# A three-layer interaction network on one core: more matmuls on zeros at the start, the rounding of the second-layer weights moved up by one group, the third output stored in two parts

### What does this kernel compute?

```python
def _cin_layer(X0, Xi, W, b):
    H = W.shape[0]
    F0_, Fi = (X0.shape[1], Xi.shape[1])
    Wr = W.reshape(H, F0_, Fi)
    return jnp.einsum('hjk,bjd,bkd->bhd', Wr, X0, Xi) + b[None, :, None]
Xi, res = X0, []
for W, b in Ws:                       # W0: 128 x 39*39, W1 and W2: 128 x 39*128
    Xi = _cin_layer(X0, Xi, W, b)
    res.append(Xi.sum(axis=2))
return jnp.concatenate(res, axis=1)
```

### Which lines change?

The constant `WARM`, the number of matmuls on zeros ahead of the first step, goes from 5 to 8. ScalarE rounds the first piece of the second-layer weights after the rounding of group 3 of the first step (counted from 0) and so on, one group earlier than before; four pieces instead of three lie between the groups, and five instead of six behind the rounding of x1. The first 896 columns of the third output are stored as soon as they are ready, and the last 128 at the end, in place of all 1024 at the end.

```diff
-WARM, WARM_TAIL = 5, 6
+WARM, WARM_TAIL = 8, 6
...
+            done = BATCH - GROUP_B
+            sp.wait_ge(s_out2, NGROUPS - 1)
+            sp.dma_start(out[2][:, 0:done], out2[:, 0:done]).then_inc(s_store, 16)
             sp.wait_ge(s_last, 1)
             sp.dma_start(out[0], out0[:, :]).then_inc(s_store, 16)
             sp.wait_ge(s_out1, NGROUPS)
             sp.dma_start(out[1], out1[:, :]).then_inc(s_store, 16)
             sp.wait_ge(s_out2, NGROUPS)
-            sp.dma_start(out[2], out2[:, :]).then_inc(s_store, 16)
-            sp.wait_ge(s_store, 48)
+            sp.dma_start(out[2][:, done:BATCH], out2[:, done:BATCH]).then_inc(s_store, 16)
+            sp.wait_ge(s_store, 64)
...
-                if t >= 4:
-                    round_w1(t - 4)
+                if t >= 3:
+                    round_w1(t - 3)
             act.wait_ge(s_consts, 3 * 16)
-            round_w1(ZT - 4)
+            round_w1(ZT - 3)
             round_x1(0)
-            for q in range(ZT - 3, CHUNKS):
+            for q in range(ZT - 2, CHUNKS):
                 round_w1(q)
```

### What does the profiler show before the change?

One profiled execution on the slowest core, in us unless ns is written; L12 is line 12 of the kernel. 1 busy time (PEld: TensorE's weight loads), 2 busy tenths in 40 slices (PEclk: granted clock), 3 DMA queues, 4 the chain that ended last, 5 costly groups with the idle time before them and its releaser, 6 DMA issues.

```text
span 1176.2 us, 20545 instructions
## 1 busy us (share of the span) xinstructions
PE 1163.3 (99%) x5344; PEld 955.2 (81%) x5344; DVE 1010.1 (86%) x2986; ACT 913.9 (78%) x2975; POOL 915.2 (78%) x906
## 2 busy tenths in 40 slices
PE   7999999999999999999999999999999999999998
PEld 4888888888888888888888888888888888888887
DVE  6999996999879997899978999689996999969984
ACT  5888886888768887788867888588885888858873
POOL 4888885888868887688867888688885888858884
PEclk8999999999999999999999999999999999999999
DMA  8322221122221122221222211222211222202001
GB/s 315 145 87 87 87 86 37 53 87 87 87 81 28 67 87 87 84 74 26 78 87 84 87 60 36 81 87 84 87 48 43 87 86 85 87 4 87 7 1 54
DMA packets 33125, 89.73 MB, mean 76 GB/s; under 512 B 22128, under 2 KB 26480, under 8 KB 28784
## 3 DMA queue, kind: packets, MB, share of 16 engines
q1 hardware_dynamic: 32432, 87.91, 21.0%
q10 hardware_dynamic: 576, 0.53, 0.1%
HBM read 86.84 MB, written 1.57 MB: 75 GB/s over the span
## 4 chain that ended last, share of the span: by engine, by line
PE 98%; DVE 1%; DMA 1%; ACT 0%; issue 0%; SPq 0%; DVEq 0%; ACTq 0%
PE y L296 25%; PE y L294 25%; PE y L295 25%; PE third L345 6%; PE third L334 6%; PE x_ps L294 4%; PE x_ps L296 4%; PE x_ps L295 4%; DMA xa<-x_all 1%; PE x_ps L307 1%; DVE acc_d L548 0%; DVE z_l L516 0%; ACT z_h L403 0%; DVE z_h L516 0%; DVE x_l L522 0%
## 5 line engine op out<-in xcount | busy, mean ns | idle before, releaser
L656 POOL TENSOR_TENSOR acc_a<-acc_a,prod 128x512 f32<-128x512 f32 x508 | 659.0, 1297 | 184.3 <-ACT prod L433 147.6
L433 ACT ACTIVATE prod<-y,xn 128x128 f32<-128x128 f32 x2032 | 583.3, 374 | 188.4 <-PE y L296 171.2
L548 DVE SCALAR_TENSOR_TENSOR acc_d<-y,xn,acc_d 128x128 f32<-128x128 f32 x2192 | 619.2, 342 | 74.6 <-PE y L296 71.8
L294 PE MATMUL y<-w_h,x_h 128*128 128x512 f32 (+1 forms) x1280 | 531.6, 415 | 1.6 <-DVE x_l L522 1.6
L296 PE MATMUL y<-w_h,x_l 128*128 128x512 f32 (+1 forms) x1280 | 498.0, 389 | 0.0
L295 PE MATMUL y<-w_l,x_h 128*128 128x512 f32 (+1 forms) x1280 | 497.5, 389 | 0.0
L294 PEld LDWEIGHTS y<-w_h,x_h 128*128 128x128 f32 x1280 | 241.4, 189 | 57.0 <-DVE x_l L522 1.9
L295 PEld LDWEIGHTS y<-w_l,x_h 128*128 128x128 f32 x1280 | 241.9, 189 | 56.2
L296 PEld LDWEIGHTS y<-w_h,x_l 128*128 128x128 f32 x1280 | 240.9, 188 | 50.3
L433 ACT ACTIVATE acc_a<-y,xn 128x128 f32<-128x128 f32 x512 | 146.9, 375 | 38.9 <-PE y L296 34.1
L403 ACT ACTIVATE z_h<-z 128x512 fp32r<-128x512 f32 (+1 forms) x220 | 133.5, 607 | 9.3 <-DVE z L505 6.1
(11 more groups left out here) (46 smaller groups left out, 543.9 us busy)
## 6 DMA issues: line engine op xcount, KB each, us to landing
xa<-x_all SPq DMA_DIRECT2D x30, 2304.0 KB, 8.7
diag<-x_row SPq DMA_DIRECT2D x256, 10.0 KB, 2.1
xn<-x_row SPq DMA_DIRECT2D x32, 80.0 KB, 8.1
w_s<-w SPq DMA_DIRECT2D x1, 2496.0 KB, 15.2
pair<-w SPq DMA_DIRECT2D x9, 256.0 KB, 10.9
xa<-x_all SPq DMA_DIRECT2D x2, 1024.0 KB, 12.3
xa<-x_all SPq DMA_DIRECT2D x2, 768.0 KB, 10.0
out<-out SPq DMA_DIRECT2D x3, 512.0 KB, 2.6
```

The source lines that it names most:

```text
L294: pe.matmul(out_, w_h, m_h, start=start, stop=False)
L433: last = act.activation(dst[:, s, :], y[bank][:, s, :], ACT.Copy, scale=xn[g % 2][:, t, CJ * c + s:CJ * c + s + 1])
L548: step = dve.scalar_tensor_tensor(out=acc, in0=y[bank][:, s, :], scalar=x, in1=acc if f else b1_row[:, :], op0=ALU.mult, op1=ALU.add)
L656: return pool.tensor_tensor(out_, in0, in1, ALU.add)
```

### What were the times without the change?

| what | value |
|---|---|
| time, median of 3 runs | 1178.1 us (1177.98 to 1178.43) |
| time of the profiled execution | 1178.04 us |
| its span | 1176.2 us |
| TensorE busy | 1163.3 us, 99% of the span |
| VectorE, ScalarE, GpSimd busy | 1010.1, 913.9, 915.2 us |
| TensorE's share of the chain that ended last | 98% |
| first step, group 0: its three matmuls | 11.43 to 12.37 us |
| first step, group 1: its three matmuls | 13.27 to 14.92 us |
| first step's x1 rounded on ScalarE | 21.88 us |
| first matmul of the second layer | 23.41 us |
| last store issued | 1173.23 us |

### Did it help?

About level: a run takes 0.18% less time than it did.

| | before | after |
|---|---|---|
| time, median of 19 runs each | 1178.35 us | 1176.16 us |
| lowest and highest | 1176.75 to 1179.82 us | 1174.87 to 1177.70 us |
| ratio, with its 95% interval | | 0.9982 (0.9974 to 0.9989) |
| profiled execution, time / span | 1178.04 / 1176.2 us | 1174.87 / 1173.1 us |
| mean granted clock in it | 0.996 | 1.000 |

The change makes the kernel 2.2 us faster, just under 0.2%. The profiled execution of after is the fastest of its 19 and is not the typical one: its clock was granted in full throughout. Times go with the mean granted clock of an execution: after, three executions at 1.000 took 1174.87 to 1175.17 us, thirteen at 0.998 or 0.999 took 1175.92 to 1176.56, and three at 0.997 took 1177.34 to 1177.70.

A forecast was written before the change was run, and what follows sets the result against it. TensorE carries 98% of the chain that ended last, so only start and end can give time back. 1178.1 - 1.2 (start) - 0.6 (end) = 1176.3 us, range 1175.2 to 1177.3.

The forecast's parts named there:

- the head: Start, before TensorE's matmuls run gapless: zeros fill its idle 3.01 us, clock stays at 2.4 GHz; 1.2 us less.
- the tail: Behind TensorE's last matmul: last store falls from 512 to 64 KB and lands sooner; 0.6 us less.
- nothing from between: The middle, where TensorE's matmuls run gapless: it stays, no time given back.
- three more matmuls would end ahead of the first group's operands: Start: three more on zeros cost about 2.6 us, end near 11.0 us, ahead of group 0's low part at 11.43.
- The gain per group: First step's groups: at full clock ScalarE and VectorE set the chain; 0.2 to 0.3 us saved a group.
- It may fall again near 16 us: First step's groups: TensorE idle a third of the time, clock may fall; start then gives 0.5 us, time 1177.0.
- The rounding: Around x1: earlier weight rounding takes one piece of about 0.5 us from behind x1; by itself shortens little.
- strongest other way: Second layer's first matmuls at full clock, bank releases 1.9 us earlier, small store saves 0.9: 1175.3 us; faster had chance 0.29.

### Why was the prediction right?

The prediction was 1176.3 us: 1.2 us from the head, 0.6 from the tail, nothing from between. Measured were 1176.16 us, 2.2 us less than before.

**The main cause.** The gain of 2.2 us is the sum of two separate parts. With the eight matmuls on zeros alone the kernel took 1.2 us less (1177.12 against 1178.34), and with the third output's store split alone 1.0 us less (1177.32). With the earlier rounding alone the time did not fall (1178.48). Zeros and split store together, with the old rounding, took 1176.09 us, as the whole change does (1176.16). The zeros' part is the clock: it is granted in full from 12 to 20 us, where before it was granted at 0.58 and 0.56. The store's part is the last landing, 1.6 us for 64 KB in place of 2.6 for 512 KB.

**The head, forecast 1.2 us: right in size and mechanism.** Before, TensorE idled 3.01 us between the zeros and the first group, kept full clock for that group, and was then granted 0.58 and 0.56 from 12 to 20 us. The prediction read from this that the idle time lowers the clock and that filling it would carry 2.4 GHz into the groups. With the zeros alone the clock is 1.00 from 8 to 20 us, and x1 is rounded 1.0 us earlier (20.86 in place of 21.88; the prediction had 20.6 for the whole change, whose profiled execution showed 20.49). That three more matmuls would end ahead of the first group's operands was tight but true: the first group starts at 11.33 us after, 11.43 before, and in the execution with the zeros alone they ended at 10.74. The gain per group, forecast even at 0.2 to 0.3 us, is not even: in the profiled executions of before and after the seven groups' first matmuls begin 0.10, 0.10, 0.11, 0.50, 0.57, 1.19 and 1.40 us earlier. Before has a second stretch at 1.2 GHz, where the second layer begins (its first matmul took 0.80 us); with the zeros alone it is still there (0.80 us again), and so the gain stayed at 1.2 us.

**"It may fall again near 16 us": the place was wrong.** The prediction feared that the idle time between groups at full clock would lower it again in the middle of the groups. In the executions that were profiled it held through all groups, and where it fell, it fell at the start of the second layer, after TensorE had waited 0.81 and 1.56 us around the last group: the first matmul there took 0.80 us (zeros alone). With the changed kernel's gaps of TensorE filled by spare matmuls all seven executions kept a clock of 1.000, and the median went to 1175.20 us, 1.0 us under the changed kernel's. So it is TensorE's gaps that let the clock fall, but the length of one wait does not decide it: in the changed kernel's profiled execution the two waits were 0.55 and 1.77 us, and the clock held.

The Trainium skill's page "TensorE: Matmul & The Clock Gate" (section "A second HAM failure mode: psum-queue depth-cycling") tells of a kernel in which short idle times of TensorE between groups of matmuls made the clock go back and forth between its two levels. The trace with the zeros alone agrees: no wait between 11 and 22.4 us was longer than 1.56 us, and the clock fell all the same.

**The tail, forecast 0.6 us: the mechanism was right, the term too small.** It measured 1.0 us. The prediction had as its nearest rows 2.6 us for 512 KB and 2.1 us for 10 KB loads, and took from them that a small store still needs about 2 us. The 64 KB store landed in 1.6 us, where the last store of before, 512 KB, took 2.6; the 2.9 us that the prediction gives to that one is what the store before it took. The 10 KB loads were the wrong yardstick; why they take longer than a store six times their size is not shown (the 240 of them issued after 60 us, when the start-up's loads are over, have a median of 2.1 us too).

The Trainium skill's page "DMA: Bandwidth & Descriptors" (section "Anatomy of one DMA — SWDGE (gpsimd) path") gives a fixed 2.0 us and the bytes at 436 GB/s for a transfer issued on GpSimd. By that an estimate is 2.15 us for 64 KB and 3.2 for 512 KB. The difference of 1.05 us agrees with the measured 1.0 us; the fixed part here, issued by SyncE, is smaller than stated, since 1.6 us was the whole.

**The rounding, forecast as little: right, with a condition.** Where the clock falls as the second layer begins, it is TensorE that is late, not ScalarE that frees the banks: with zeros and split store but the old rounding TensorE was busy for the whole of 24 to 28 us, at a clock of 0.63. With the gaps filled and so a steady clock the earlier rounding is worth 0.67 us (1175.20 against 1175.87 with the old rounding), for there TensorE idled 0.82 us until ScalarE had freed the first bank. The prediction's strongest other way, 1175.3 us with full clock through the second layer's first matmuls and banks freed earlier, is what three of 19 executions did (1174.87 to 1175.17).

**What stays open.** Why the clock falls in one execution of the same kernel and holds in another is not shown. In the changed kernel itself the place of the fall was not seen, since its profiled execution had none. It is inferred from the traces with the zeros alone and with zeros and split store. That zeros and split store with the old rounding reach the same median as the whole change is in part chance: there five of nine executions kept a clock of 1.000, of the whole change three of 19. Compared by the medians at the same clock, the changed kernel is 0.95 us faster at 1.000 and 0.1 below.

### What carries over to other kernels?

Before a long gapless stretch, look at the granted clock of the start-up by short stretches of time: idle time that seems to cost nothing can lower the clock of work that follows on the critical path (here to 0.58 and 0.56), and matmuls on anything at hand paid for themselves here, as they ended before the real operands arrived. Store the ready part of an output early, so that only a small piece lies behind the last instruction; that was worth 1.0 us here. An improvement of buffer release shows its worth only where the engine that waits for the buffers is fast enough to wait; measure it with the clock steady.

### What did the runs show of the hardware that was not expected?

- With the zeros alone the clock fell after waits that were each at most 1.56 us long, with matmuls between them (the second layer's first matmul took 0.80 us, at full clock 0.50 us), not only after the 3.01 us of the kernel before. A wait of 1.77 us at the same place left it full in the profiled execution of the changed kernel.
- The same kernel's times stand at levels that go with the mean granted clock: after, about 1175.0, 1176.2 and 1177.5 us at 1.000, 0.998 to 0.999 and 0.997; with the gaps filled only one level is left, 1174.36 to 1175.36 us. A median of this kernel is thus set by how often the clock falls for a short while in the first 30 us; from 32 to 1170 us the granted clock was 1.00 in every profiled execution.
